# GpSimd takes over the layer norm's inverse root from VectorE, and the spectra copies and the store move in the order

**Profiler page.** How to read it: one execution, slowest core, us unless ns; L and a number is a source line. 1 busy time by engine, 2 the same in 40 slices (tenths; PEclk the granted TensorE clock), 3 DMA queues, 4 the chain that set the end, 5 groups by cost and what they waited for, 6 DMA issues and landing times.

```text
span 1211.1 us, 30946 instructions; the slowest of 8 cores (1202.6 to 1211.1 us)
## 1 busy us (share of the span) xinstructions
PE 929.3 (77%) x12953; PEld 597.2 (49%) x12953; DVE 683.2 (56%) x1403; ACT 637.2 (53%) x1118; POOL 359.3 (30%) x337
## 2 busy tenths in 40 slices
PE   4467888888788888878888878888885692974837
PEld 1135566666666666666666663333111252553724
DVE  5766676766676566767665663324102376446356
ACT  1356655565555566555655658777984520631220
POOL 3742245422364322554222211112110430320010
PEclk9556688998898899889988997889898555555558
DMA  6357766566774758665656643434421100000000
GB/s 158 92 132 146 168 135 149 114 141 150 160 146 104 143 122 175 139 147 116 142 110 147 130 127 104 120 90 116 114 67 22 48 1 0 1 1 1 0 1 9
DMA packets 216319, 120.66 MB, mean 100 GB/s; under 512 B 183586, under 2 KB 184914, under 8 KB 216180
## 3 DMA queue, kind: packets, MB, share of 16 engines
q1 hardware_dynamic: 216180, 118.68, 43.9%
HBM read 61.60 MB, written 10.89 MB: 60 GB/s over the span
## 4 chain that ended last, share of the span: by engine, by line
PE 36%; DVE 31%; ACT 20%; issue 10%; DMA 2%; SPq 1%; ACTq 0%; POOL 0%; DVEq 0%
PE bank L203 14%; ACT dev L730 5%; ACT squares L719 4%; ACT rows L787 3%; DVE dev L894 3%; PE bank L620 3%; DVE half_inv L876 3%; DVE dev L886 2%; DVE spec L910 2%; DVE newton L861 2%; DVE newton L859 2%; PE bank L582 2%; ACT half_inv L711 2%; PE bank L1302 2%; DVE spec_y L898 2%
## 5 line engine op out<-in xcount | busy, mean ns | idle before, releaser
L1091 POOL TENSOR_TENSOR hidden<-dev,hidden 128x512 f16<-128x512 f32 x160 | 189.6, 1185 | 557.7 <-ACT hidden L734 557.7
L730 ACT ACTIVATE dev<-dev,shift,gain 128x512 f32<-128x512 f32 x160 | 130.4, 815 | 249.7 <-DVE dev L894 249.6
L886 DVE TENSOR_SCALAR dev<-bank,bias 128x512 f32<-128x512 f32 x160 | 119.5, 747 | 144.0 <-PE bank L203 140.7
L894 DVE TENSOR_TENSOR dev<-dev,scale 128x512 f32<-128x512 f32 x160 | 116.7, 729 | 44.3 <-DMA scale<-rstd_dram 44.2
L203 PE MATMUL bank<-inv_y,half_inv 104*128 104x256 f16 x768 | 120.9, 300 | 23.9 <-DVE half_inv L876 23.9
L719 ACT ACTIVATE squares<-dev 128x512 f32<-128x512 f32 x160 | 99.4, 621 | 68.6 <-DVE dev L886 68.2
L203 PEld LDWEIGHTS bank<-inv_y,half_inv 104*128 104x128 f16 x768 | 99.0, 149 | 67.1 <-DVE half_inv L876 31.2
L203 PE MATMUL bank<-fwd_y,rows 128*128 128x52 f16 x1536 | 108.3, 228 | 23.3 <-DVE spec_y L898 21.5
L203 PE MATMUL bank<-hidden,conv_w 128*128 128x512 f16 x384 | 122.7, 434 | 0.6 <-issue 0.6
L203 PEld LDWEIGHTS bank<-fwd_y,rows 128*128 128x128 f16 x1536 | 101.3, 168 | 29.4 <-DVE spec_y L898 23.2
L481 PE MATMUL bank<-squares,mean_sel 128*32 128x64 f32 x2560 | 78.3, 248 | 43.8 <-ACT squares L719 43.8
(11 more groups left out here) (263 smaller groups left out, 1540.3 us busy)
## 6 DMA issues: line engine op xcount, KB each, us to landing
scale<-rstd_dram SPq DMA_DIRECT2D x160, 256.0 KB
mix_w<-in_mix_w SPq DMA_DIRECT2D x16, 624.0 KB, 8.2
mix_w<-hidden SPq DMA_DIRECT2D x132, 64.0 KB, 2.0
rstd_dram<-rstd SPq DMA_DIRECT2D x160, 32.0 KB
spec_dram<-stage SPq DMA_DIRECT2D x32, 156.0 KB, 3.0
mixed<-spec_dram SPq DMA_DIRECT2D x16, 312.0 KB, 3.4
variants<-hidden SPq DMA_DIRECT2D x60, 64.0 KB, 2.0
rows<-hidden SPq DMA_TRANSPOSE x128
```

The source lines that it names most:

```text
L730: act.activation(chunk, chunk, ACT.Gelu if 1 <= P < LAYERS else ACT.Identity, bias=shift[:, P:P + 1], scale=gain[:, P:P + 1]).then_inc(s[" ...
L886: dve.tensor_scalar(dev_chunk(g, t), conv_bank(g, t)[:], 1 / W_SCALE, bias[:, P:P + 1], ALU.mult, ALU.add).then_inc(s["dev_ready"], 1)
L894: dve.tensor_tensor(d, d, scale[n % SCALES][:], ALU.mult).then_inc(s["normed"], 1)
L1091: pool.tensor_tensor(state[:, QCOLS + t * CHUNK:QCOLS + (t + 1) * CHUNK], dev_chunk(g, t), state[:, t * CHUNK:(t + 1) * CHUNK], ALU.subtra ...
```

**Timings so far.**

| what | value |
|---|---|
| median of three runs | 1225.71 us |
| the profiled execution | 1212.89 us |
| its span, slowest core | 1211.1 us (cores: 1202.6 to 1211.1) |
| TensorE busy | 929.3 us, 77% |
| VectorE busy | 683.2 us, 56% |
| ScalarE busy | 637.2 us, 53% |
| GpSimd busy | 359.3 us, 30% |
| chain that ended last | TensorE 36%, VectorE 31%, ScalarE 20%, issue 10% |

**Reference program.**

```python
def layer_norm(x, g, b):
    mu = jnp.mean(x, axis=-1, keepdims=True)
    var = jnp.mean((x - mu) ** 2, axis=-1, keepdims=True)
    return (x - mu) * jax.lax.rsqrt(var + EPS) * g + b

h = layer_norm(x @ fc0_w + fc0_b, ln0_g, ln0_b)
h = jnp.transpose(h, (0, 3, 1, 2))
for i in range(LAYERS):                      # LAYERS = 4
    w1 = w1r[i] + 1j * w1i[i]
    w2 = w2r[i] + 1j * w2i[i]
    x1 = spectral_conv(h, w1, w2)            # rfft2, mix 12 + 12 rows of modes, irfft2
    x2 = jnp.einsum('bchw,oc->bohw', h, conv_w[i]) + conv_b[i][None, :, None, None]
    h = x1 + x2
    h = jnp.transpose(h, (0, 2, 3, 1))
    h = layer_norm(h, ln_g[i], ln_b[i])
    if i < LAYERS - 1:
        h = gelu(h)
    h = jnp.transpose(h, (0, 3, 1, 2))
```

**Change tried.** VectorE keeps two operations of a half: it adds epsilon to the variance (`k == 0`) and makes the seed (`k == 1`). The rest is done by GpSimd, as ten operations in place of eight, because the two fused multiply-adds of two tensors are each split in two. GpSimd does them at t = 0 and t = 4, after `low_h` of that chunk and before the centering. VectorE no longer splits the root around the spectra copies, which now follow the seed directly; `spec_y_low` for f = 3 goes ahead of the normalization of its chunk. In SyncE's program the load of a chunk's scale stands ahead of the stores of rstd. There is one new wait: the next half's epsilon waits until the root before it is ready.

```diff
--- before.py
+++ after.py
@@ -287,7 +287,6 @@
     MIX_BANKS = ((0, 2), (1,))
 
     ROOT_OPS = 10
-    ROOT_FIRST = 5
     STORE_AT = {1: 0, HALF_NCH + 1: 1}
     AHEAD = SCALES - 1
     MODES_AT, TOKENS_AT = 3, 3
@@ -412,12 +411,12 @@
             if g == FORWARD + 1:
                 stack(0, EARLY_UNITS)
             for t in range(NCH):
+                if 0 <= NCH * g + t + AHEAD < NCH * SLOTS:
+                    load_scale(NCH * g + t + AHEAD)
                 if t in STORE_AT:
                     of, half = (g, 1) if STORE_AT[t] == 0 else (g + 1, 0)
                     if 0 <= of < SLOTS:
                         store_rstd(of, half)
-                if 0 <= NCH * g + t + AHEAD < NCH * SLOTS:
-                    load_scale(NCH * g + t + AHEAD)
                 if t == MODES_AT and has_forward(g - 2):
                     store_modes(g - 2)
                     load_mixed(g + 2)
@@ -844,6 +843,9 @@
             root = rstd[half][:]
             if k == 0:
                 dve.wait_ge(s["var_added"], HALF_NCH * (n + 1))
+                if n > 0:
+
+                    dve.wait_ge(s["rstd_ready"], n)
                 dve.tensor_scalar(var_eps[:], var_ps[half], EPS, None, ALU.add).then_inc(s["var_read"], 1)
                 return
             if k == 1:
@@ -853,23 +855,7 @@
                     dve.wait_ge(s["rstd_stored"], 16 * COPIES * (n - 1))
                 op = dve.tensor_scalar(root.bitcast(mybir.dt.int32), var_eps[:].bitcast(mybir.dt.int32), -0.5,
                                        float(0x5F1FFFF9), ALU.mult, ALU.add)
-            else:
-                dve.wait_ge(s["rstd_step"], (ROOT_OPS - 2) * n + k - 1)
-            if k in (2, 5):
-                op = dve.tensor_tensor(newton[:], root, root, ALU.mult)
-            elif k == 3:
-                op = dve.scalar_tensor_tensor(out=newton[:], in0=newton[:], scalar=-0.703952253, in1=var_eps[:],
-                                              op0=ALU.mult, op1=ALU.mult)
-            elif k in (4, 9):
-                op = dve.scalar_tensor_tensor(out=root, in0=newton[:], scalar=1.681914091 if k == 4 else 1.875,
-                                              in1=root, op0=ALU.add, op1=ALU.mult)
-            elif k == 6:
-                op = dve.tensor_tensor(newton[:], newton[:], var_eps[:], ALU.mult)
-            elif k == 7:
-                op = dve.tensor_scalar(var_eps[:], newton[:], 0.375, -1.25, ALU.mult, ALU.add)
-            elif k == 8:
-                op = dve.tensor_tensor(newton[:], newton[:], var_eps[:], ALU.mult)
-            op.then_inc(s["rstd_ready" if k == ROOT_OPS - 1 else "rstd_step"], 1)
+            op.then_inc(s["rstd_step"], 1)
 
         def half_low(g, f):
             dve.wait_ge(s["inv_half_high"], D_FILLS * (g - nq) + f + 1)
@@ -1006,20 +992,21 @@
         def root_ops(g, t, steps):
 
             of, half = (g, 1) if t < HALF_NCH else (g + 1, 0)
-            if t % HALF_NCH == 0 and 0 <= of < SLOTS:
+            if 0 <= of < SLOTS:
                 for k in steps:
                     root_op(of, half, k)
 
         for g in range(-1, SLOTS):
             following = g + 1 < SLOTS
             for t in range(NCH):
+                if t == FORWARD_W_AT and has_forward(g - 1):
+                    spec_y_low(g - 1, 3)
                 if g >= 0:
                     normalize(g, t)
-                if t == FORWARD_W_AT and has_forward(g - 1):
-                    spec_y_low(g - 1, 3)
                 if following:
                     deviation(g + 1, t)
-                root_ops(g, t, range(ROOT_FIRST))
+                if t % HALF_NCH == 0:
+                    root_ops(g, t, range(2))
                 if has_forward(g - 2) and not has_last_modes(g - 2) and t == 2:
                     mix_low(g - 2, 0)
                 if has_forward(g - 1) and t == 2:
@@ -1034,7 +1021,6 @@
                     if t == FORWARD_W_AT:
                         take_spectra(g - 1, 0)
                         take_spectra(g - 1, 1)
-                root_ops(g, t, range(ROOT_FIRST, ROOT_OPS))
                 if has_forward(g - 1):
                     if t in VARY_AT:
                         take_variants(g - 1, VARY_AT[t])
@@ -1058,6 +1044,28 @@
 
     def pool_program(pool):
 
+        def root_rest(g, half):
+
+            n = 2 * g + half
+            root = rstd[half][:]
+            for k in range(ROOT_OPS):
+                pool.wait_ge(s["rstd_step"], ROOT_OPS * n + k + 1)
+                if k in (0, 4):
+                    op = pool.tensor_tensor(newton[:], root, root, ALU.mult)
+                elif k in (1, 5):
+                    op = pool.tensor_tensor(newton[:], newton[:], var_eps[:], ALU.mult)
+                elif k == 2:
+                    op = pool.tensor_scalar(newton[:], newton[:], -0.703952253, 1.681914091, ALU.mult, ALU.add)
+                elif k in (3, 9):
+                    op = pool.tensor_tensor(root, newton[:], root, ALU.mult)
+                elif k == 6:
+                    op = pool.tensor_scalar(var_eps[:], newton[:], 0.375, -1.25, ALU.mult, ALU.add)
+                elif k == 7:
+                    op = pool.tensor_tensor(newton[:], newton[:], var_eps[:], ALU.mult)
+                else:
+                    op = pool.tensor_scalar(newton[:], newton[:], 1.875, None, ALU.add)
+                op.then_inc(s["rstd_ready" if k == ROOT_OPS - 1 else "rstd_step"], 1)
+
         def center_weights(layer, piece, part):
 
             b = FOLDS * (4 * layer + piece)
@@ -1113,6 +1121,10 @@
             for t in range(NCH):
                 if g >= 0:
                     low_h(g, t)
+                if t % HALF_NCH == 0:
+                    of, half = (g, 1) if t == 0 else (g + 1, 0)
+                    if 0 <= of < SLOTS:
+                        root_rest(of, half)
                 if layer < LAYERS and quad < 2:
 
                     piece, part = divmod(2 * t, NCH)
```

**Estimate beforehand.** The prediction took a chain round VectorE, ScalarE and TensorE to bound the steady tower, with no engine full. A third of the 105 us bound, 35 us, gave 1190 us, between 1160 and 1222 us 8 times in 10.

**Effect.** Faster: a run takes 3.0% less time than it did.

The changed kernel takes 1186.53 us (median of four runs, 1184.48 to 1188.42), beside 1224.17 us for the kernel before in the same comparison: a ratio of 0.9702, 95% interval 0.9644 to 0.976. The page of the profiled execution, on the slowest core, shows VectorE's busy time down from 683.2 to 575.4 us and GpSimd's up from 359.3 to 496.0 us; VectorE's share of the chain that ended last falls from 31% to 17%, while GpSimd, SyncE's queue and the transfers, 3% of it together before, now have 19%.

The account below looks back on a forecast made before the run.

Parts of the forecast that it names:

- 6.5 us a step as a bound, a third of it kept: Steady tower: at most 6.5 us a step freed, some 105 us over 16 steps; a third counted, 2.2 us a step.
- 2.3 us at t = 4, 4.2 us at t = 0: VectorE's root, twice a step: moving eight operations away frees about 2.3 us at t = 4 and 4.2 us at t = 0.
- ScalarE's idle time of 4.88 us: At t = 0: ScalarE stands idle for 4.88 us until the normalization behind VectorE's root is done.
- Behind the last transforms nothing is gained: Steps behind the last transforms: the head sets the pace there, so no gain.
- GpSimd's root stays mostly off the path: GpSimd's ten operations: about 4 us a half, mostly off the path, as the scale is needed two or more chunks later.
- The way to a slower kernel: GpSimd's queue delays the root, stores land late, normalization at t = 4 waits for its scale; slower kernel given chance 0.07.
- My 1240 us: End time if half of the 40 halves come 2 us late: 40 us minus the gain at t = 4.

**Why the prediction was right in its sum and wrong in its parts.**

**The main cause.** The kernel is faster because eight dependent operations of the root left VectorE's program, where they stood twice a step between one chunk and the next (a step of the tower has eight chunks, t = 0 to 7; half of its root is made at t = 0 and half at t = 4, and SyncE stores it and loads it back as the scale of the chunks that are normalized next). With everything else of the change kept and those operations alone put back on VectorE, the kernel took 1211.07 us, a ratio of 0.996 to the kernel before; the whole change has 0.9702. So the move is worth about 2.6% by these ratios (24.5 us, or 2%, by the medians), and the order of copies, loads and stores by itself 0.4%.

**"6.5 us a step as a bound, a third of it kept": the sum held.** I forecast 2.2 us in each of 16 steps and 1190 us; the steady step became 1.9 us shorter (41.2 to 39.3 us) and the kernel took 1186.53 us. I took the third from TensorE's idle time, 7 us a step of which much had other causes; that was a guess at a share and not read from a row. That the total came so close is partly luck: 26.3 us of the gain lie in the 14 steps from step 2 to step 15 and none in the first two, where I had forecast 2.2 us each; 5.3 us lie in three later steps, where I had forecast nothing; and the first normalization comes 4.5 us later (40.8 us for 36.3 us), which I had not looked at. The 1225.71 us from which I subtracted were themselves high: two later sets of runs of the kernel before gave 1217.11 and 1215.08 us.

**"2.3 us at t = 4, 4.2 us at t = 0": the step that failed.** I ranked the halves by the length of VectorE's root, and the longer one turned out to be worth little in a steady step. With only the root of t = 0 put back on VectorE, the 14 steady steps took 551.6 us; with the whole root there 574.3 us, and in the changed kernel 549.4 us. So 22.7 of 24.9 us come from t = 4, 1.6 us a step, as far as the two can be told apart with the half of t = 4 moved first. There TensorE truly waited: its waits for ScalarE's squares and for VectorE's spectra copies came to 24.6 us between 130 and 740 us of the kernel before, and 1.7 us are left, all for the squares. At t = 0 the time from one normalization to the next fell by 2.75 us and the two behind it grew by 3.2 us. ScalarE's idle time of 4.88 us that I priced there delayed the end of the kernel little: TensorE had other work meanwhile, the mix of the modes above all. Its rows of the kernel before show no wait from 315.54 to 322.35 us:

```profile
315.89 1.60 PE L582 MATMUL bank<-variants,mix_w 128*32 128x16 f32 x104
317.42 1.46 PE L203 MATMUL bank<-hidden,conv_w 128*128 128x512 f16 x3
318.67 1.02 PE L203 MATMUL bank<-inv_y,half_inv 104*128 104x256 f16 x6
319.62 0.43 PE L481 MATMUL bank<-squares,mean_sel 128*32 128x64 f32 x16
319.87 1.10 PE L582 MATMUL bank<-variants,mix_w 128*32 128x16 f32 x104
```

**What took it back at t = 0.** Two things, one shown in part and one argued. VectorE's waits for scales rose from 4.7 to 54.0 us between 130 and 740 us; the loads stand behind row transposes in SyncE's program and land 3.9 us (median) after their issue. Without two of the four transposes these waits fell to 4.2 us and the stretch from t = 0 to t = 3 became 1.4 us shorter (14.7 to 13.3 us), though leaving them out also takes their traffic away. With the transposes only put behind the loads the kernel took 1195.71 us, and TensorE waited 11.9 us for rows in place of 5.0 us. What remains, another 1.8 us or so of the 3.2 us, I put down to TensorE's own work in that stretch; that is argued from the traces and no run isolates it. TensorE was busy there 11.4 of 14.2 us a step before, so a shorter root could free little. Its pauses within the mix, which no engine ends, grew from 0.48 to 0.85 us of that stretch, and the normalizations of t = 1 and t = 2 became 0.35 us longer each, beside GpSimd; neither was taken away alone.

**"Behind the last transforms nothing is gained": wrong.** The three steps beside the head (the tower's last dense layers) took 152.7 us before and 147.4 us after, and 152.5 us with the root of t = 0 on VectorE. That is 5 us, and there it is the half at t = 0 that brings it; what it releases there was not looked into.

**"GpSimd's root stays mostly off the path": right in the steady steps only, and short of the whole.** Its length was forecast well: 4 us, measured 4.16 us (median of 320). But with the ten operations left out (the seed alone as the root) the kernel took 1159.27 us. In the 14 steady steps that is 9.1 us. In the first two steps, 70.7 us with them and 58.2 us without, root, store and load follow one another with less beside them: TensorE is busy 47 of the 70 us from 60 to 130 us, and 280 of the 330 us from 130 to 460 us. GpSimd, SyncE's queue and the transfers went from 3% to 19% of the chain that ended last, and without the ten operations they have 6%.

**The way to a slower kernel** was a late store and a normalization at t = 4 that waits for its scale. It did not come about: VectorE's idle time ahead of that normalization is 0.47 us a step in the changed kernel, the same with the whole root on VectorE in the new order, and 0.45 us with the stores first again. There the scale is issued some 9 us ahead in either order and lands in about 4 us, so it is not late. My 1240 us also do not follow from their terms: 40 us less 16 times 2.3 us would end near 1229 us. The order of load and store did matter elsewhere: with the stores first again the kernel took 1199.18 us, a ratio of 0.9862, so about half of the gain was gone; the load for t = 3 was then issued 4.1 us ahead in place of 10.8 us. I had given that part of the change no price at all, and before that run held it for worth at most 5.5 us; with the root on VectorE the whole new order was worth 0.4%. The two parts belong together: a root that is ready at another time needs a queue that does not wait for it.

How far the halves add up in the total stays open to a few us. By the medians the half at t = 0 is worth 10 us (1196.47 less 1186.53 us, from different sets of runs), by the distances from the first normalization of the first step to that of the last step 5.7 us; the stretches outside them differ by 3 us, and no run tells why.

**What to carry to other kernels.**

Before you price a wait, look whether the engine behind the waiting one has work of its own in that moment: behind 4.88 us of ScalarE's idle time there was 0.16 us a step to gain in the steady part, where TensorE was busy with the mix, while at t = 4, where TensorE waited too, 1.6 us a step came of the 2.5 us by which that chunk got shorter. When work moves to another engine, its end comes at another time, so go through every queue that waits for it in order; a store that waits for a result should stand behind the loads that don't need it (1199.18 us with the stores first, 1186.53 us with the loads first). A new order only helps where one of the two can afford to wait: with the row transposes put behind the scale loads the waits were traded (1195.71 us), and only fewer transposes took them away (1169.57 us).

**What the runs showed of the hardware.**

VectorE and GpSimd hold each other up when both work from SBUF. The normalization reads two tiles of SBUF; its mean at t = 1 and t = 2, beside GpSimd's operations, is 1.03 and 1.04 us in the changed kernel and 0.68 us before, while the deviation, which reads PSUM and one bias, kept its mean (0.747 us before, 0.748 us after; the 622 of them that ran beside GpSimd took 0.748 us too). It works the other way too: the GpSimd operation that began at 318.07 us, beside a normalization from 318.00 to 318.69 us, took 0.77 us against a median of 0.293 us on its line, and ended just behind it. The Trainium skill, page "SBUF — State Buffer", section "Who interferes with whom", says that a VectorE instruction with two SBUF inputs and a GpSimd instruction that reads SBUF share a port as an exclusive lock, and that the order of issue decides who blocks; the trace agrees in both directions, with the numbers above.

TensorE pauses in the mix without waiting for any engine. The mix is 104 small matmuls in about 1.1 us, each with its weight load. In the changed kernel a core has 11.1 pauses of over 0.8 us between two of these matmuls, 16.5 us together (6.9 pauses and 10.6 us before); the traces' instruction queue moves packets of 16,384 bytes, and a pause ends 1.47 us (median of 89) after the last of them landed, 91% between 1.0 and 2.0 us, where only 13% of moments taken at random lie. So TensorE seems to run out of instructions there; no run tests it. The pauses do not simply go with the kernel's speed: with two transposes left out, in 1169.57 us, a core has 8.4 of them. The Trainium skill, page "Runtime: NRT & Kernel Launch", section "Instruction fetch mechanics", says that engines refill their instruction memory in blocks of 16 KiB and that the cost of crossing a block is mostly hidden; the block size agrees with the packets of 16,384 bytes in the trace, and in this dense stretch the cost seems not to be hidden (16.5 us of pauses a core).
